# Attention steps of a six-layer kernel: the residual ahead of the sum of products, squares of k ahead of the exponential, their sum behind the rotated product

**Trace summary.** The page is one execution under the profiler, slowest core; times in us unless marked ns, Lnnn a source line. Parts: engine busy times, 40 slices in busy tenths (PEclk is TensorE's granted clock), DMA queues, the critical chain, the costliest instruction groups (busy, mean ns, idle before and its releaser), DMA issues.

```text
span 4016.2 us, 117349 instructions
## 1 busy us (share of the span) xinstructions
PE 3412.5 (85%) x46276; PEld 2796.0 (70%) x46276; DVE 3347.9 (83%) x4946; ACT 1971.3 (49%) x3942; POOL 2258.2 (56%) x1502
## 2 busy tenths in 40 slices
PE   4776888888888888888888888888888888888888
PEld 3555777766777766777776777776677776677776
DVE  4887999976999976999985999985999985999985
ACT  2333555543555543555553555553555553555553
POOL 2334666654666654666663566663666663666662
PEclk8887999999999998999998999999999998999998
DMA  1000000000000000000000000000000000000000
GB/s 40 7 7 29 1 0 0 0 11 18 1 0 0 0 0 28 1 0 0 0 0 28 1 0 0 0 0 28 1 0 0 0 0 28 1 0 0 0 0 21
DMA packets 41739, 25.72 MB, mean 6 GB/s; under 512 B 18316, under 2 KB 40080, under 8 KB 40848
## 3 DMA queue, kind: packets, MB, share of 16 engines
q1 hardware_dynamic: 41616, 23.99, 2.1%
HBM read 21.88 MB, written 2.10 MB: 6 GB/s over the span
## 4 chain that ended last, share of the span: by engine, by line
DVE 34%; PE 32%; ACT 16%; issue 15%; DVEq 1%; SPq 0%; POOL 0%; ACTq 0%; DMA 0%; POOLq 0%
PE banks L554 30%; DVE banks L1011 12%; DVE t L1005 12%; ACT sq L460 5%; ACT prob L468 5%; ACT sq L464 5%; DVE xf L1037 2%; PE banks L608 1%; DVE xs_lo L995 1%; DVE t L1020 1%; DVE x_l L927 1%; DVE x_nm L914 1%; DVEq L1037 0%; PE banks L800 0%; DVE ssq L1031 0%
## 5 line engine op out<-in xcount | busy, mean ns | idle before, releaser
L354 POOL TENSOR_TENSOR rinv<-rinv,neghalf 128x16 f32<-128x16 f32 x384 | 1123.7, 2926 | 32.0
L460 ACT ACTIVATE sq<-banks 128x512 f32<-128x512 f32 x384 | 229.6, 598 | 1280.1 <-PE banks L554 1280.1
L364 POOL TENSOR_TENSOR qk<-t,rinv 128x1024 f32<-128x1024 f32 x384 | 730.3, 1902 | 31.8 <-DVE t L1020 2.2
L352 POOL TENSOR_SCALAR rinv<-ssq 128x16 f32<-128x16 f32 x384 | 96.0, 250 | 1080.5 <-DVE ssq L1031 1080.5
L554 PE MATMUL banks<-wqkv_hi,xs_hi 128*128 128x512 f32 (+1 forms) x1536 | 599.5, 390 | 39.9 <-DVE t L1020 37.4
L554 PE MATMUL banks<-wqkv_hi,xs_lo 128*128 128x512 f32 (+1 forms) x1536 | 529.6, 345 | 20.6 <-DVE xs_lo L995 20.6
L554 PE MATMUL banks<-wqkv_lo,xs_hi 128*128 128x512 f32 (+1 forms) x1536 | 527.2, 343 | 0.0
L1005 DVE TENSOR_TENSOR t<-banks,tab 128x1024 f32<-128x1024 f32 x384 | 470.1, 1224 | 60.1 <-ACT sq L464 14.4
L1020 DVE TENSOR_TENSOR t<-banks,t 128x1024 f32<-128x1024 f32 x384 | 470.4, 1225 | 39.3
L686 PE MATMUL banks<-ident,qk 128*128 128x128 f32 x3072 | 482.3, 281 | 17.2 <-ACT v L478 2.5
L1011 DVE TENSOR_TENSOR banks<-banks,tab 128x1024 f32<-128x1024 f32 x384 | 473.2, 1232 | 13.2
(11 more groups left out here) (122 smaller groups left out, 6741.6 us busy)
## 6 DMA issues: line engine op xcount, KB each, us to landing
wcur<-in_L_ffn_Wqkv_dram SPq DMA_DIRECT2D x6, 1536.0 KB, 6.4
wcur<-in_L_ffn_Wo_dram SPq DMA_DIRECT2D x6, 512.0 KB, 7.3
xr<-in_x_dram SPq DMA_DIRECT2D x4, 512.0 KB, 6.6
ctxs<-in_ctx_dram SPq DMA_DIRECT2D x32, 64.0 KB, 1.7
out_dram<-xr SPq DMA_DIRECT2D x8, 256.0 KB, 2.4
wcur<-in_L_ffn_W_dram SPq DMA_DIRECT2D x6, 341.0 KB
wcur<-in_L_ffn_W_dram SPq DMA_DIRECT2D x6, 128.0 KB
wcur<-in_L_ffn_b_dram SPq DMA_DIRECT2D x30, 0.5 KB
```

Source lines behind the costliest of these rows:

```text
L354: pool.tensor_tensor(rinv[:, k, :, :], rinv[:, k, :, :], neghalf[:, :].rearrange("p (a b) -> p a b", a=2), ALU.pow).then_inc(S("a_rinv"), 1)
L364: pool.tensor_tensor(qk[:, k, :, :, :], t1[:, k, :, :, :], rinv[:, k, :, :].unsqueeze(3).to_broadcast([P, 2, HH, DH]), ALU.mult).then_inc( ...
L460: act.activation(sq[:, k, 0, :, :], src[:, 0, :].rearrange("p (h d) -> p h d", d=DH), ACT.Square).then_inc(S("a_sq_q"), 1)
```

**Old kernel.**

| | before |
|---|---|
| median of 3 runs | 4020.34 us (4019.94 to 4022.11) |
| profiled execution, its own time | 4018.08 us |
| its span in the profile | 4016.2 us |
| mean granted TensorE clock | 0.963 |
| TensorE matmuls busy | 3412.5 us (85%) |
| VectorE busy | 3347.9 us (83%) |
| GpSimd busy | 2258.2 us (56%) |
| ScalarE busy | 1971.3 us (49%) |

**Reference program.**

```python
def attn_layer(x, Wqkv, qs, ksc, Wo):            # six layers, b = 64, n = 64, DIM = 128, 16 heads of 64
    qkv = x @ Wqkv
    q, k, v = jnp.split(qkv, 3, -1)
    ...
    q = l2norm(q) * qs
    k = l2norm(k) * ksc
    ...
    q = q * cos * scale + rotate_half(q) * sin * scale
    k = k * cos * inv + rotate_half(k) * sin * inv
    out = local_attention(q, k, v)               # window 32, softmax
    return out.transpose(0, 2, 1, 3).reshape(b, n, INNER) @ Wo

# after a gated cross attention over x, for each of the layers:
#   x = shift_tokens(x) -> attn_layer -> added to x;  shift_tokens(x) -> ffn_layer -> added to x
```

**Modification.**

- VectorE, in a step: the residual of the unit before stands between the crossed product (`direct`) and the sum (`add_products`), instead of behind the sum and the split of x. The sum of squares of unit s+3 stands first in step s, directly behind the rotated product of that unit, instead of ahead of the rotated product of the next.
- ScalarE: the squares of k stand ahead of the exponential. x is copied for the tile after the next one, behind the reading out of the transposed x, instead of for the next one directly ahead of its transpose.
- `xf` has a zeroed padding tile at either end, and `oT` starts as zeros, so that the first step of a layer makes an output and a residual as well (into the padding tile), and the first four steps come into the loop that before began with the second four.

```diff
+OUTS = UNITS + 1
+COPIES = TILES + 1
...
-        xf = sb("xf", [P, TILES, DM])
+        xf = sb("xf", [P, TILES + 2, DM])
...
+            pool.memset(oT[:, :, :], 0.0).then_inc(S("p_const"), 1)
+            for pad in (0, TILES + 1):
+                pool.memset(xf[:, pad, :], 0.0).then_inc(S("p_const"), 1)
...
                 if within(i, k, 4):
                     if k % 2 == 0:
-                        copy_x(l, 2 * i + k // 2 + 2)
                         evac_x(l, 2 * i + k // 2 + 2, k // 2 % 2)
+                        if within(i, k, 6):
+                            copy_x(l, 2 * i + k // 2 + 3)
                     squares_q(l, s + 4, k % 2)
+                if within(i, k, 4):
+                    squares_k(l, s + 4, k % 2)
                 if within(i, k, 1):
                     exps(n + 1)
-                if within(i, k, 4):
-                    squares_k(l, s + 4, k % 2)
                 act.wait_ge(S("a_otr"), n)
...
                 evac_x(l, 1, 1)
+                copy_x(l, 2)
...
-                if after_first(i, k):
-                    heads_out(n - 1, (k + 1) % 2)
+                heads_out(n - 1, (k + 1) % 2)
...
-                    scores(n + 1, n - 1)
+                    scores(n + 1, l * OUTS + 4 * i + k + 1)
...
             def step(l, i, k):
                 s, n = 4 * i + k, l * UNITS + 4 * i + k + 1
                 if within(i, k, 3):
+                    sum_squares(l, s + 3, (k + 3) % 2)
+                if within(i, k, 3):
                     direct(l, s + 3)
+                residual(l, s, 2 * i + (k - 1) // 2)
+                if within(i, k, 3):
                     add_products(l, s + 3, (k + 3) % 2)
                 if k % 2 == 0 and within(i, k, 4):
                     split_x(l, 2 * i + k // 2 + 2, k // 2 % 2)
-                if after_first(i, k):
-                    residual(l, n - 1, 2 * i + (k - 1) // 2)
...
-                if within(i, k, 3):
-                    sum_squares(l, s + 3, (k + 3) % 2)
                 if within(i, k, 4):
                     rotated(l, s + 4, k % 2)
...
     last = UNITS // 4 - 1
-    for k in range(4):
-        step(l, 0, k)
-    with eng.Fori(1, last) as i:
+    with eng.Fori(0, last) as i:
```

More of the change, by code:

```diff
@@ L252, in load_mlp @@
                     sp.dma_start(dst, src).then_inc(wm_loaded, 16)
-                hold(sp, S("a_y"), l * UNITS)
+                hold(sp, S("a_y"), l * OUTS)
                 load_attn(wcur[:, C_QKV:C_WO], Wqkv[one, :, :].rearrange("l p n -> (l p) n"))
@@ L294, in _ @@
             pool.memset(xv[:, :, :, :, :, :], 0.0).then_inc(S("v_cleared"), 1)
-            pool.wait_ge(S("p_const"), 3)
+            pool.wait_ge(S("p_const"), 6)
             def inverse_deviation(rs, var, eps, rstd, t):
@@ L393, in _ @@
             act.sem_inc(S("const_done"), 1)
-            act.wait_ge(S("p_const"), 3)
+            act.wait_ge(S("p_const"), 6)
             act.activation(tgates[:, :], gates[:, :], ACT.Tanh).then_inc(S("gates_ready"), 1)
@@ L448, in copy_x @@
                 act.wait_ge(S("a_xT"), l * TILES + t)
-                act.activation(xc[:, :], tile_of(xf, t), ACT.Copy).then_inc(S("a_xc"), 1)
+                act.activation(xc[:, :], tile_of(xf, t + 1), ACT.Copy).then_inc(S("a_xc"), 1)
             def evac_x(l, t, par):
@@ L649, in transpose_x @@
             def transpose_x(l, t):
-                pe.wait_ge(S("a_xc"), l * TILES + t + 1)
+                pe.wait_ge(S("a_xc"), l * COPIES + t + 1)
                 mm(TB[0:64, 0, 0:XW], xc[:, 0:64], identw[:, :])
@@ L783, in _ @@
                 transpose_qk(l * UNITS + 1, 0, l * UNITS + 2)
-                scores(l * UNITS + 1, l * UNITS)
+                scores(l * UNITS + 1, l * OUTS)
                 pe.wait_ge(S("a_sum"), l * UNITS + 3)
@@ L790, in shifted @@
                 def shifted(g):
-                    xg = xf[:, bass.ts(g, GT), :]
+                    xg = xf[:, bass.ds(GT * g + 1, GT), :]
                     dst = FX.rearrange("p (t d) -> p t d", t=GT)
@@ L842, in _ @@
                 hold(pe, S("w1_split"), l + 1)
-                hold(pe, S("a_res"), (l + 1) * UNITS)
+                hold(pe, S("a_res"), (l + 1) * OUTS)
                 def shifted_next(g):
@@ L971, in norm_out @@
                 dve.wait_ge(S("x_rstd2"), t + 1)
-                dve.tensor_scalar(tile_of(xf, t), tile_of(xr, t), xmv2[:, 0:1], xrs2[:, :],
+                dve.tensor_scalar(tile_of(xf, t + 1), tile_of(xr, t), xmv2[:, 0:1], xrs2[:, :],
                                   ALU.subtract, ALU.mult).then_inc(S("x_out"), 1)
@@ L1031, in sum_squares, with residual @@
                 dve.tensor_reduce(ssq[:, k, :, :], sq[:, k, :, :, :], AX.X, ALU.add).then_inc(S("a_ssq"), 1)
[L1033 to L1037, removed]
+            def residual(l, u, t):
+                dve.wait_ge(S("a_y"), l * OUTS + u + 1)
+                dve.wait_ge(S("a_res"), l * OUTS + u)
+                dve.tensor_tensor(tile_of(xf, t + 1), tile_of(xf, t + 1), Y, ALU.add).then_inc(S("a_res"), 1)
             SC = SB_[:, :, 0:PAIRS * SEQ].rearrange("p h (r k) -> p h r k", k=SEQ)
@@ L1142, in _ @@
                 run_steps(dve, l, step, first_group)
-                residual(l, (l + 1) * UNITS, TILES - 1)
+                residual(l, UNITS, TILES - 1)
                 hold(dve, wm_loaded, (l + 1) * 16 * MLP_DMAS)
@@ L1159, in _ @@
             with dve.Fori(0, GROUPS) as g:
-                dve.scalar_tensor_tensor(xr[:, bass.ts(g, GT), :], xf[:, bass.ts(g, GT), :], tgates[:, 1:2], xr[:, bass.ts(g, GT), :],
+                dve.scalar_tensor_tensor(xr[:, bass.ts(g, GT), :], xf[:, bass.ds(GT * g + 1, GT), :], tgates[:, 1:2], xr[:, bass.ts(g, GT), :],
                                          ALU.mult, ALU.add).then_inc(S("final_ready"), 1)
@@ L1175, in run_steps @@
         after_last(k)
-def after_first(i, k):
-    return not isinstance(i, int) or 4 * i + k > 0
 def run_x_steps(eng, step):
```

**Predicted.** A loop through VectorE bounds odd steps at 7.35 us, TensorE's queue even ones at 7.75. A pair takes 15.1 to 15.2 us instead of 15.91; 144 us over 192 pairs, 135 kept, gives 3885 us, between 3835 and 3955.

**After the run.** Faster: a run takes 6.1% less time than it did.

| | before | after |
|---|---|---|
| median | 4020.61 us (4 runs) | 3777.39 us (4 runs, 3774.43 to 3777.93) |
| ratio | | 0.9393, 95% interval [0.9377, 0.9409] |
| span in the profile | 4016.2 us | 3775.6 us |
| mean granted TensorE clock | 0.963 | 0.962 |
| a pair of attention steps | 15.91 us | 14.67 us |

The account below looks back on a forecast made before the run.

Parts of the forecast that it names:

- The residual stands ahead of the scores and its place frees TensorE: Attention step: residual ahead of the sum frees the scores about 1.2 us sooner; the row maximum's 0.29 us wait goes.
- A new loop of four VectorE passes, the residual, the projection and both squares sets 7.35 us in the odd step: Odd attention step: passes, residual and latency make 5.05 us, projection and both squares 2.3, so 7.35 us.
- In the even step TensorE's queue behind the later exponential sets 7.75 us: Even attention step: 1.75 us until v is free, then transposes, output, x, values, scores and projection; 7.75 us.
- A pair saves 0.75 us, 144 in all, kept at 135: Two attention steps take 15.1 to 15.2 us instead of 15.91; 144 us over 192 pairs, 135 kept for copies and waits.
- The rest of the kernel is left alone: Outside the attention stage: about 965 us, which the change leaves alone.
- The sum of squares between the two products hides latency: VectorE: the sum of squares parts rotated and crossed product, hiding latency of dependent instructions; no separate size given.
- The strongest case for slower: TensorE's queue: exponential about 0.6 us later delays transposes; 0.3 us in each of 384 steps costs 115 us, 4135 us; slower 0.07.

**Why the prediction had the side right and the size wrong.**

The main cause of the 243 us is where VectorE's residual stands: the scores, and in TensorE's queue the next projection, stood behind it. Moved alone ahead of the sum of products, it takes 4019 us to 3887, 132 us less; put back alone in the changed kernel it costs 449 us (4226 against 3777, a single run). That is more than it gave, since in the changed kernel the sum of squares, 1.12 us, stands in the same loop ahead of it, and in the kernel before it did not. The second cause is the squares of k ahead of the exponential: on top of the moved residual they take 3887 us to 3780, 107 us less, as TensorE's wait of 0.60 us a step for the values goes. The early copy of x, the padding and the merged loop together take 52 us (3780 to 3728); padding and merged loop had 20 in a run of their own (4022 to 4002), and the early copy was not tried alone. The new place of the sum of squares gives 49 back (3728 to 3777). These steps were added in this order; in another order their sizes differ, as the 449 us show.

- "The residual stands ahead of the scores and its place frees TensorE": right. TensorE's idle time of 0.97 us behind it in the odd step is gone after, and so is the row maximum's wait of 0.29 us.
- "A new loop of four VectorE passes, the residual, the projection and both squares sets 7.35 us in the odd step": nearly right, 7.28 measured, in part by luck, since two misses cancel. The four passes and the residual took 4.87 us up to the projection (1011.18 to 1016.05), not 5.05, and the projection with both squares 2.41 up to the next rotated product (1018.46), not 2.30. Nor is the loop quite new: before the change the chain of waits already ran from the sum of products over residual, scores, projection, squares and exponential to the rotated product. The change takes three things out of its 7.83 us in an odd step, the residual up to TensorE's start (0.34 us, 1008.78 to 1009.12), the scores (0.95, to 1010.07) and the exponential (0.54), and puts in the sum of squares (1.12) and the residual's 0.20 us on VectorE, which comes to 7.32.
- "In the even step TensorE's queue behind the later exponential sets 7.75 us": this is the step that failed. It took 7.39, with two terms sized too high: when the values are ready, and how long TensorE's queue then takes to the projection. The timeline of that even step in the changed kernel:

```profile
1003.58 0.62 ACT L473 ACTIVATE prob<-prob 128x512 f32<-128x512 f32 x1
...
1003.79 1.23 DVE L1011 TENSOR_TENSOR t<-banks,tab 128x1024 f32<-128x1024 f32 x1 [0.30 <-ACT sq L469]
1004.11 0.59 ACT L502 ACTIVATE oT<-banks 128x512 f32<-128x512 f32 x1
1004.26 0.42 PEld L682 LDWEIGHTS banks<-ident,prob 128*128 128x128 f32 x4 [0.27 <-ACT prob L473]
...
1004.58 0.60 ACT L483 ACTIVATE v<-banks 128x512 f32<-128x512 f32 x1
...
1004.75 1.14 PE L693 MATMUL banks<-ident,qk 128*128 128x128 f32 x8
...
1005.73 1.06 PE L561 MATMUL banks<-wcur,oT 128*128 128x128 f32 x8
...
1006.72 0.38 PE L561 MATMUL banks<-identw,xc 128*64 128x192 f32 x1
...
1007.19 0.70 PE L561 MATMUL banks<-v,probT 64*64 64x65 f32 x32
1007.82 0.39 PE L561 MATMUL banks<-localb,identb 128*128 128x256 bf16 x2
...
1008.14 0.69 PE L561 MATMUL banks<-qkT 64*64 64x64 f32 x32
...
1008.77 0.50 PE L561 MATMUL banks<-wqkv_hi,xs_hi 128*128 128x512 f32 x1
...
1010.47 0.60 ACT L469 ACTIVATE sq<-banks 128x512 f32<-128x512 f32 x1
```

  From the rotated product to the projection it took 4.98 us (1003.79 to 1008.77). The forecast's 7.75 less its 2.3 for projection and squares leaves 5.45 for the same stretch: 1.75 until the values are free and 3.70 from there. The values were ready 1.39 us behind the rotated product (1004.58 + 0.60 - 1003.79), 0.36 sooner, and TensorE shows no wait for them, only 0.27 us for the exponential. From there to the projection it took 3.59 us (1005.18 to 1008.77), 0.11 less. In both stretches the busy times of neighbours overlap: the exponential, the copy of the output and the values are busy 0.62 + 0.59 + 0.60 = 1.81 us and take 1.60 (1003.58 to 1005.18), and TensorE's output, x, product with the values and scores are busy 1.06 + 0.38 + 0.70 + 0.39 + 0.69 = 3.22 us and take 3.04 (1005.73 to 1008.77). The projection and the squares behind it came to 2.30 us (1008.77 to 1011.07), as forecast, with 0.11 more to the next rotated product, so the step missed by 0.47 - 0.11 = 0.36 us.
- "A pair saves 0.75 us, 144 in all, kept at 135": the pair saved 1.25. Of the 108 us missing, 83 are the two steps ((7.35 + 7.75 - 14.67) x 192), 12 the rounding of 0.81 to 0.75, and 9 the margin that was then taken off, which no row supported. That is 104, and that the count comes out so near to the 108 is luck: 192 pairs at 1.25 us would be 240 us, but the first four starts of the rotated product in a layer keep their distance (24.9 us before, 24.7 after), so that the six attention parts, from the first rotated product to the last, gave 222 us (2966 to 2744). The rest of the kernel gave the others.
- "The rest of the kernel is left alone": missed by about 20 us, 4.3 us in each of the five gaps between the attention parts. With padding and merged loop alone the kernel took 4002.21 us, with the time from the last rotated product of a layer to the first of the next at 108.7 us instead of 112.9 and the attention steps unchanged. VectorE's 26.9 us of idle time ahead of the table's product, five times in all, went with it. It may be that fewer instructions had to be fetched there, which would fit the smaller packet counts of the instruction queues (70 and 9 instead of 88 and 35), but this is not shown: the padding and the loop were not tried apart.
- "The sum of squares between the two products hides latency": true, but the sign of its worth was wrong. It hides 0.12 us between the rotated and the crossed product (1.25 us apart with the sum of squares put back, where the pass behind them starts 1.12 to 1.14 us later when it doesn't depend on the one ahead). But it had been the work that covered ScalarE's squares: with it put back the kernel took 3728.17 us, 49 us less than the whole change, as the rotated product then no longer waits for them and the 1.12 us of the sum stand beside ScalarE's squares and not behind them.
- The strongest case for slower, the later exponential delaying TensorE: the delay is there, 0.27 us of TensorE's wait for the exponential in the step shown, but the same order brings the values 0.5 us nearer to the exponential, and on top of the residual it saved 107 us.

**What to carry to other kernels.**

When several engines pass one unit of work round, list the loop across their queues, and the queue positions on it, before counting any engine's busy time: a 0.28 us instruction in the wrong place of a queue held back two other engines and was worth 132 us here. Fill each wait on the loop with work whose inputs are already there, such as the sum of squares of the unit before; moving that filler away cost 49 us although it hid a latency. And build the time of a queue from start to start of its instructions, as their busy times overlap: three of ScalarE's, busy 1.81 us, took 1.60 here, and TensorE's groups, busy 3.22 us, took 3.04. A margin that no row supports, 9 us here, is best left off the number and put into the range.

**What the runs showed of the hardware.**

Two passes of VectorE of 1.21 to 1.23 us start 1.12 to 1.14 us apart when the second doesn't depend on the first (L1011 to L1037 and L1037 to L1017 after), and 1.25 us apart when it does (L1011 to L1017 with the sum of squares put back). The Trainium skill, Perfetto Trace Analysis, section on the DVE / Act Engine Instruction, says that the profile counts an instruction up to the acknowledgement of its writes while the next may begin to fetch its data before that; the trace agrees, with some 0.1 us of overlap. The Trainium skill, VectorE: DVE Perf Modes, section "The DRAIN you can't avoid", reports that eight copies took the same time with a semaphore behind each as with one behind the last. Every pass here signals a semaphore too; what costs 0.11 to 0.13 us here is that a pass waits for the one directly ahead, and no run parts the wait itself from the data that it waits for.

TensorE's matmul row, whose ends are modelled, reached 98.66 us of 100 and VectorE's 98.42, at a granted clock of 1.00, in the windows view of the kernel with the sum of squares put back; both engines can run almost full beside each other:

```profile
1020.00:1120.00 100.00, 98.66 (x1454) 80.88 (x1453) 98.42 (x133) 61.56 (x126) 70.18 (x43) 1.00 0.00 0
```

With the residual put back in the changed kernel TensorE's matmuls were busy 83.19 us of 100 (from 1070 to 1170 us), and the granted clock of that window was 1.00 too, the upper of the two levels of 1.2 and 2.4 GHz. In the 30 us ahead of the first steady steps of that layer (1020 to 1050 us), where they were busy 20.65 us, it was 0.81 to 0.84.
